# Scratch memory laid out like the attention stacks, with fewer and larger transfers out of it

## The edit

The slots are reordered so that K takes parts 0, 1, 2, 0, 1, 0 and Q takes 0, 0, 0, 1, 1, 2. Scratch memory has the order of the stacks: side (K or Q), parity of the head, eight slots (two unused), rows, tokens. K and Q stacks become one tile, so half a stack is read back by one transfer of 128 partitions by two sides by 2 KB, where it was four transfers of 48 partitions. The two shift rows of a half go in one transfer. The parts are written per parity, five transfers each. The unused slots are read back too, so they are written once at the start, from the freshly set stacks: the SyncE queue waits for the memsets, which now cover K and Q, and issues four transfers, ahead of its first load of x.

```diff
-K_PART = (0, 0, 0, 1, 1, 2)
-Q_PART = (0, 1, 2, 0, 1, 0)
-SLOTS = len(K_PART)
-RUNS = ((0, 3), (3, 2), (5, 1))
-HEAD_ROWS = SLOTS * HD
+K_PART = (0, 1, 2, 0, 1, 0)
+Q_PART = (0, 0, 0, 1, 1, 2)
+RUNS = ((0, 3), (3, 2))
+USED = len(K_PART)
+HEAD_ROWS = USED * HD
 TILE_ROWS = 64
+SLOTS = TILE_ROWS // HD
+PARITY_WRITES = 2 * len(RUNS) + 1
 SHIFT_ROW = HEAD_ROWS
...
         self.minus_half = sb("minus_half", [P, 2, TILES])
-        self.k_stack = [sb(f"k_stack{k}", [P, PAIRS, TOK], BF16) for k in range(2)]
-        self.q_stack = [sb(f"q_stack{k}", [P, PAIRS, TOK], BF16) for k in range(2)]
+        self.stack = [sb(f"stack{k}", [P, 2, PAIRS, TOK], BF16) for k in range(2)]
+        self.k_stack = [t[:, 0, :, :] for t in self.stack]
+        self.q_stack = [t[:, 1, :, :] for t in self.stack]
...
-def prepare(nc, core, w, ctx):
+def prepare(nc, core, w, scratch, ctx):
...
     stacks_set = early.sem("stacks_set")
+    free_slots_written = early.sem("free_slots_written")
     ones_set = early.sem("ones_set")
...
         sp.dma_start(core.rope[:, :, :], w["rope"]).then_inc(load_rope, 16)
+        sp.wait_ge(stacks_set, 3)
+        for side in range(2):
+            for parity in range(2):
+                sp.dma_start(scratch[side, parity, USED:SLOTS, :, :].rearrange("s (d r) n -> (s d) (r n)", r=PAIRS),
+                             core.stack[0][0:(SLOTS - USED) * HD, side, :, :].rearrange("p r n -> p (r n)")
+                             ).then_inc(free_slots_written, 16)
...
         pool.memset(core.zeros[:, :], 0.0).then_inc(stacks_set, 1)
-        for stack in core.k_stack:
-            pool.memset(stack[:, :, :], 1.0).then_inc(stacks_set, 1)
+        for stack in core.stack:
+            pool.memset(stack[:, :, :, :].rearrange("p e r n -> p (e r n)"), 1.0).then_inc(stacks_set, 1)
         pool.wait_ge(stacks_set, 3)
...
             wait_apart(sp, shift_rows_ready, b.number() * 2 + (hf + 1))
+            rows = core.stack[b.odd][SHIFT_ROW:SHIFT_ROW + TILE_ROWS + 1:TILE_ROWS, 1, 4 * hf:4 * hf + 4, :]
+            sp.dma_start(rows.rearrange("q r n -> q (r n)"), shift_rows[hf][:, :]).then_inc(shifted[hf], 16)
+
+        def parts_out(b):
+
             for parity in range(2):
-                row = parity * TILE_ROWS + SHIFT_ROW
-                sp.dma_start(core.q_stack[b.odd][row:row + 1, 4 * hf:4 * hf + 4, :].rearrange("q r n -> q (r n)"),
-                             shift_rows[hf][4 * parity:4 * parity + 4, :]).then_inc(shifted[hf], 16)
+                own = slice(parity * 64, (parity + 1) * 64)
+                split = parts[own, :, :, :]
+                for s, m in RUNS:
+                    to = scratch[:, parity, s:s + m, :, :].rearrange("e s r n -> e r s n")
+                    sp.dma_start(to[0], split[:, 0:m, sides - 1, :]).then_inc(parts_written, 16)
+                    sp.dma_start(to[1], split[:, Q_PART[s]:Q_PART[s] + 1, 0, :].broadcast_to([P // 2, m, TOK])
+                                 ).then_inc(parts_written, 16)
+                k_and_q = split.rearrange("p k e n -> p (k e) n")[:, sides - 1:2 * sides + 1:sides + 1, :]
+                sp.dma_start(scratch[:, parity, USED - 1, :, :].rearrange("e r n -> r e n"), k_and_q
+                             ).then_inc(parts_written, 16)
...
             prs = slice(4 * hf, 4 * hf + 4)
-            for parity in range(2):
-                for side, to in ((0, core.k_stack[b.odd][stack_rows(parity), prs, :]),
-                                 (1, core.q_stack[b.odd][stack_rows(parity), prs, :])):
-                    src = scratch[side, :, parity * 64:(parity + 1) * 64, :].rearrange(
-                        "s (d r) n -> s d r n", r=PAIRS)[:, :, prs, :].rearrange("s d r n -> s d (r n)")
-                    sp.dma_start(to.rearrange("q r n -> q (r n)"), src).then_inc(stacked[hf], 16)
+            src = scratch.rearrange("e a s (d r) n -> e (a s d) r n", r=PAIRS)[:, :, prs, :].rearrange("e p r n -> p e (r n)")
+            sp.dma_start(core.stack[b.odd][:, :, prs, :].rearrange("p e r n -> p e (r n)"), src).then_inc(stacked[hf], 16)
...
-                wait_apart(sp, stacked[0], times(i, 1, n) * 64)
-                wait_apart(sp, stacked[1], times(i, 1, n) * 64)
-                for s, m in RUNS:
-                    k = K_PART[s]
-                    src = parts[:, k:k + 1, sides - 1, :]
-                    if m > 1:
-                        src = src.broadcast_to([P, m, TOK])
-                    sp.dma_start(scratch[0, s:s + m, :, :].rearrange("s r n -> r s n"), src).then_inc(parts_written, 16)
-                    sp.dma_start(scratch[1, s:s + m, :, :].rearrange("s r n -> r s n"),
-                                 parts[:, Q_PART[s]:Q_PART[s] + m, 0, :]).then_inc(parts_written, 16)
-                wait_apart(sp, parts_written, times(i, 2, n) * (32 * len(RUNS)))
+                wait_apart(sp, stacked[0], times(i, 1, n) * 16)
+                wait_apart(sp, stacked[1], times(i, 1, n) * 16)
+                parts_out(b)
+                wait_apart(sp, parts_written, times(i, 2, n) * (32 * PARITY_WRITES))
                 stack_in(b, i, on, 0)
...
-            wait(act, shifted[hf], b.number() * 32)
+            wait(act, shifted[hf], b.number() * 16)
             act.activation(shift_rows[hf][:, :], m0[:, :].bitcast(BF16)[0:half_heads, SHIFTS_AT:SHIFTS_AT + TOK], ACT.Copy).then_inc(shift_rows_ready, 1)
...
                 if s % half_heads == 0:
-                    pe.wait_ge(shifted[s // half_heads], b.number() * 32 + 32)
+                    pe.wait_ge(shifted[s // half_heads], b.number() * 16 + 16)
...
                 if s % half_heads == 0:
-                    pe.wait_ge(stacked[s // half_heads], b.number() * 64 + 64)
+                    pe.wait_ge(stacked[s // half_heads], b.number() * 16 + 16)
...
         late.begin(kind, eng)
-        final("sync", early, stacks_set=3)
+        final("sync", early, free_slots_written=64)
         attn0.at(-2)
...
-    final("sync", attn0, s_in_psum=n * HEADS, stacked0=n * 64, stacked1=n * 64)
+    final("sync", attn0, s_in_psum=n * HEADS, stacked0=n * 16, stacked1=n * 16)
     if kind == "gpsimd":
...
     n = x.shape[0]
-    scratch = nc.dram_tensor("score_parts", (2, SLOTS, P, TOK), BF16, kind="Internal").ap()
+    scratch = nc.dram_tensor("score_parts", (2, 2, SLOTS, P // 2, TOK), BF16, kind="Internal").ap()
     w = dict(weights, x=x)
...
         attn0 = attention(nc, core, 0, (0, 1, 2, 3, 4, 5, 6, 7), scratch, places[0], x_dram=x)
-        early, late = prepare(nc, core, w, places[1])
+        early, late = prepare(nc, core, w, scratch, places[1])
         places[1].close()
         ffn0_ = ffn0(nc, core, attn0, places[2])
         places[0].close()
```

More of the change, by code:

```diff
@@ L666, in split @@
             pool.wait_ge(exact_ready, times(b, 0, n))
-            wait(pool, parts_written, times(b, -1, n) * (32 * len(RUNS)))
+            wait(pool, parts_written, times(b, -1, n) * (32 * PARITY_WRITES))
             pool.tensor_tensor(parts[:, 0, :, :], exact[:, :, :], zeros, op=ALU.add).then_inc(part0_ready, 1)
@@ L726, in take_qk @@
             act.activation(exact[:, 0, :], m1[:, 0:TOK], ACT.Copy).then_inc(qk_taken, 1)
-            wait(act, parts_written, times(b, -1, n) * (32 * len(RUNS)))
+            wait(act, parts_written, times(b, -1, n) * (32 * PARITY_WRITES))
             act.activation(parts[:, 0, 0, :], m1[:, 0:TOK], ACT.Copy).then_inc(part0_ready, 1)
```

## What the kernel has to compute

```python
def reference(...):            # cut to what matters
    x = _layernorm(x + _L0_attn_ref(x, w_qkv, w_out, b_out))
    x = _layernorm(x + _L0_ffn_ref(x, W_fc, ln_w, ln_b, W_proj))
    x = _layernorm(x + _L1_attn_ref(x, ln_g, ln_b, W_kv, W_x, W_xa, W_out))
    x = _layernorm(x + _L1_ffn_ref(x, w_gate, w_up, w_down))
    return x

# _L0_attn_ref
    q = _apply_rope(q, cos_emb, sin_emb)
    k = _apply_rope(k, cos_emb, sin_emb)
    scores = jnp.einsum('bhqd,bhkd->bhqk', q, k) / jnp.sqrt(jnp.asarray(hd, x.dtype))
    attn = jax.nn.softmax(scores, axis=-1)
    out = jnp.einsum('bhqk,bhkd->bhqd', attn, v)
# _L1_attn_ref
    scores = jnp.einsum('bhqd,bhkd->bhqk', qk, qk)
    a1 = jax.nn.softmax(scores, axis=-1)
    a1 = jnp.einsum('gh,bhqk->bgqk', W_x, a1)
    o1 = jnp.einsum('bhij,bhjd->bhid', a1, v)
```

## Where the time went without the edit

| what | value |
|---|---|
| median of 3 runs | 1616.8 us |
| time of the profiled execution, its span | 1622.02 us, 1620.2 us |
| TensorE matmuls busy, mean granted clock | 1536.9 us (95%), 0.967 |
| VectorE, ScalarE, GpSimd busy | 1249.4, 1058.5, 921.5 us |
| first attention, 100 to 600 us: TensorE busy, clock, bytes moved | 472.38 of 500 us, 0.96, 95 GB/s |
| second attention, 800 to 1440 us: the same | 636.57 of 640 us, 1.00, 76 GB/s |
| TensorE (matmuls) waiting for the shift rows, 800 to 1440 us | 0.7 us in total |
| score matmul of L975 (49 rows by 256 columns), median | 271 ns, of 2048 |
| median from issue to landing of a parts transfer | 1.8 to 2.3 us |

### Its profile

How to read it: one execution, slowest core, us unless ns; L and a number is a source line. 1 busy time by engine, 2 the same in 40 slices (tenths; PEclk the granted TensorE clock), 3 DMA queues, 4 the chain that set the end, 5 groups by cost and what they waited for, 6 DMA issues and landing times. The chain is left out here.

```text
span 1620.2 us, 55946 instructions
## 1 busy us (share of the span) xinstructions
PE 1536.9 (95%) x17756; PEld 1134.2 (70%) x17756; DVE 1249.4 (77%) x3472; ACT 1058.5 (65%) x2532; POOL 921.5 (57%) x1065
## 2 busy tenths in 40 slices
PE   4999999999999889996999999999999999998998
PEld 3444444444444357774998888898888888897997
DVE  5778787788888659996787888888888877874666
ACT  0577777677777766673677777777777777774332
POOL 4445444354545125555687777887777887762222
PEclk7899999999999999996999999999999999999999
DMA  7333333333333100002222222222222222210211
GB/s 207 109 99 112 99 105 106 105 94 98 111 105 106 58 23 29 26 29 85 78 83 76 76 73 85 74 82 75 74 75 85 75 80 76 71 42 21 64 61 54
DMA packets 170167, 129.07 MB, mean 80 GB/s; under 512 B 13036, under 2 KB 143224, under 8 KB 170104
## 3 DMA queue, kind: packets, MB, share of 16 engines
q1 hardware_dynamic: 169136, 127.65, 25.4%
q10 hardware_dynamic: 968, 0.60, 0.1%
HBM read 60.56 MB, written 54.53 MB: 71 GB/s over the span
## 5 line engine op out<-in xcount | busy, mean ns | idle before, releaser
L839 DVE TENSOR_REDUCE shifts<-bank 128x2 bf16<-128x512 f32 x1024 | 688.7, 689 | 192.1 <-PE bank L989 186.8
L787 ACT ACTIVATE probs<-bank 128x512 f32<-128x512 f32 x1024 | 576.4, 593 | 135.2 <-PE bank L975 127.7
L937 PE MATMUL bank<-values,probs 64*128 64x129 f32 x8192 | 580.1, 277 | 3.8 <-DVE o_even L807 0.7
L937 PEld LDWEIGHTS bank<-values,probs 64*128 64x128 f32 x8192 | 527.7, 189 | 30.3 <-issue 10.4
L975 PE MATMUL bank<-q_stack,k_stack 49*128 49x256 bf16 x2048 | 387.0, 276 | 28.2 <-DMA q_stack<-shift_rows 26.2
L989 PE MATMUL bank<-k_stack,q_stack 48*128 48x256 bf16 x2048 | 384.8, 279 | 14.8 <-DMA q_stack<-score_parts 8.9
L594 POOL TENSOR_TENSOR values<-mix,v_in 128x1024 f32<-128x1024 f32 x128 | 302.0, 2360 | 0.0
L975 PEld LDWEIGHTS bank<-q_stack,k_stack 49*128 49x128 bf16 x2048 | 158.5, 95 | 156.6 <-issue 76.8
L603 POOL TENSOR_TENSOR o_odd<-o_odd,scaled 128x256 f32<-128x256 f32 x224 | 163.3, 729 | 162.1 <-ACT scaled L710 161.8
L710 ACT ACTIVATE scaled<-bank,recips 128x128 f32<-128x128 f32 x448 | 137.5, 357 | 88.6 <-DVE recips L833 88.6
L989 PEld LDWEIGHTS bank<-k_stack,q_stack 48*128 48x128 bf16 x2048 | 149.1, 96 | 35.9 <-DVE shifts L839 11.9
(11 more groups left out here) (156 smaller groups left out, 2166.7 us busy)
## 6 DMA issues: line engine op xcount, KB each, us to landing
score_parts<-parts SPq DMA_DIRECT2D x128, 192.0 KB, 2.3
k_stack<-score_parts SPq DMA_DIRECT2D x256, 96.0 KB
q_stack<-score_parts SPq DMA_DIRECT2D x256, 96.0 KB
score_parts<-parts SPq DMA_DIRECT2D x128, 128.0 KB, 2.2
score_parts<-parts SPq DMA_DIRECT2D x128, 64.0 KB, 1.8
x_in_f<-x_all SPq DMA_DIRECT2D x64, 128.0 KB, 2.0
x_in<-in_L_attn_x SPq DMA_DIRECT2D x32, 128.0 KB, 3.1
q_stack<-shift_rows SPq DMA_DIRECT2D x256, 2.0 KB
```

The costliest lines, as they stand in the source:

```text
L787: act.activation(probs[:, s % RING, :, :].rearrange("p t n -> p (t n)"), s2[s % 2][:, :], ACT.Exp, scale=scale).then_inc(exp_done, 1)
L839: dve.tensor_reduce(shifts[:, :, hf, col], s1[s % 2][:, :].rearrange("p (t n) -> p t n", t=TILES), op=ALU.max, axis=AX.X, negate=True).the ...
L937: return pe.matmul(pv_bank(h)[:, q * (D + 1):(q + 1) * (D + 1)], probs[rows, h % RING, t, q * P:(q + 1) * P], values[b.odd][rows, t, h, :] ...
```

## Forecast, written ahead of the run

The prediction took TensorE to bound the second attention and its shift-row wait, through the SyncE queue loop, to be the first attention's recoverable loss. Sum: 1616.8 - 22 + 8.5 = about 1603 us; predicted 1604, between 1590 and 1624.

## On the chip

The kernel now needs 1.5% more time.

The changed kernel takes 1639.96 us (median; 1634.39 to 1644.96) where the kernel before takes 1616.81 us on the same chip: a ratio of 1.0152, 95% interval 1.0129 to 1.0176. I had said 1604. It is slower: the interval lies above 1.

What follows compares the result with a forecast made beforehand.

Steps and rivals of the forecast that it cites:

- shorter queue work buys nothing: Second attention: TensorE busy 636.6 us of 640, transfer waits about 1 us, so no gain there from shorter SyncE queue work.
- ten parts transfers "at 0.47 us" each: SyncE queue, both attentions: ten parts transfers instead of six add 4 x 0.5 = +2.0 us ahead of the shift rows.
- A third more stack bytes delay nobody, as the transfers are early: Stack read-back: a third more bytes, for the two unused slots, were to delay nobody; no time was charged.
- The first attention: First attention: nearly all of the 19.3 us shift-row wait goes, with some lost clock; 22 us saved over 32 batches.
- the shift rows would land 1.4 us earlier: First attention, each step: +2.0 us for parts, -2.1 for stack transfers, -1.3 for shifts; shift rows about 1.4 us earlier.
- The start: Kernel start: first load of x issued at 10.8 us instead of 2.24, behind memsets and four transfers; about +8.5 us.
- the case against: Merged transfer and 64-partition writes slower than counted, shift rows no sooner, only the start's loss left: 1626 us; slower overall 0.15.

## Afterwards

### Why the prediction was wrong

**The outcome.** The change cost 23 us (1616.81 to 1639.96 us, ratio 1.0152) because the second attention grew from 704.3 to 737.1 us. Its cause is the issue time of the ten parts transfers, which stand on the SyncE queue between GpSimd's last part and the stack: they take 6.5 us where six took 3.1. With six of the ten issued about 4 us sooner, while the queue was idle, and number, bytes and form of all transfers as in the changed kernel, the second attention took 702.1 us instead of 733.8 and the kernel 1604.29 instead of 1636.99 us.

**The step that failed: "shorter queue work buys nothing" in the second attention, so it was left out of the sum.** TensorE was busy 636.6 of 640 us there, and I read that as room. It says only that little is to be gained, and nothing of what a longer chain costs. The landings in the traces show the chain (medians of 26 steps of the second attention, worked out from the semaphore updates; the last column is the changed kernel with six parts transfers issued sooner):

| us | before | changed | six sooner |
|---|---|---|---|
| first parts issue to the shift rows landed | 10.5 | 11.5 | 11.6 |
| first parts issue to the half stack landed | 10.3 | 12.1 | 12.1 |
| first parts issue to the first score that uses this stack | 11.3 | 12.3 | 15.2 |
| from there to the next first parts issue | 10.8 | 10.8 | 6.9 |
| whole step | 22.1 | 23.0 | 22.1 |

Before, the shift rows landed 0.6 us and the stack 1.0 us ahead of their first use. The changed kernel made the way to the stack 1.8 us longer: 3.5 us more for the parts' issue, 0.3 more for their landing, 1.9 less from the first stack issue to the landed half. TensorE then started 0.1 us after the stack had landed, each step grew by about 1.0 us (0.9 in the median, 1.06 in the mean of all), and 32 of them make the 33 us. When the kernel before wrote ten parts transfers instead of six, with no merged stack transfer to pay for them, the way from the first parts issue to the end of the shift rows' issue took 12.4 us instead of 9.0, the second attention 844.2 us, and the whole kernel 1.131 of its time before.

**A term that was mis-sized: ten parts transfers "at 0.47 us" each.** I took the issue time from transfers of 128 partitions and expected +2.0 us. The new ones, of 64 partitions and with no more bytes, took 0.61 us each, 0.65 from one start to the next: +3.5 us. Halving a transfer did not make its issue cheaper but dearer, in the old layout too (0.61 to 0.66 us for the eight halves of the step looked at). The Trainium skill, page "DMA: Bandwidth & Descriptors", section "Anatomy of one DMA — SWDGE (gpsimd) path", puts the fixed cost of about 2 us, for transfers issued by GpSimd, mostly in the completion and calls descriptor generation small. For the landing the SyncE queue agrees here (64 KB in 2.1 us, 96 KB in 2.3 us); ten issues in a row on one queue are not small here, 6.5 us against one landing of about 2.

**"A third more stack bytes delay nobody, as the transfers are early": they were not early, but their bytes are not the cause.** The merged 512 KB transfer lands 4.0 us after its issue, just before its use, and it is the transfer waited for most often (26 times, 10.7 us in 640). But counted from the first stack issue it lands sooner than the four transfers that it replaces (3.9 us against 5.8). With 192 KB transfers and no unused slots, landing in 3.6 us, the second attention took 744.3 us on another chip: it was no faster, and TensorE then waited 25.0 us for the shift rows behind two stack issues instead of one. By the fit of the same section, which is for GpSimd's path, an estimate for 512 KB is 2.0 + 1.2 = 3.2 us; measured were 4.0.

**The first attention: the size came out, the working did not.** It went from 524.0 to 504.8 us, -19 where I had said -22, with the waits for shift rows in 500 us down from 19.3 to 2.6 us and the granted clock of that window up from 0.96 to 0.99. I had it that the shift rows would land 1.4 us earlier, because less is issued ahead of them. Counted from the first parts issue they landed later, 11.5 us instead of 10.7 (medians). What got shorter is the other part of the loop, from the first shifted score of a step to its first parts issue: 3.8 us instead of 5.1. There stand the second half's stack and shift rows, which take 0.36 and 0.57 us of issue instead of 2.9 and 1.3, and the sum counted no stack issue there. That -19 lies so near -22 is in good part luck.

**The start, and the case against.** The start lost 6.8 us (50.3 to 57.1), where I had said 8.5: the first load of x was issued at 10.44 us, as forecast at 10.8. Without the extra writes the start was 51.2 us. These two terms sum to -12 us; the missing +33 is the second attention. The case that I held against the forecast, transfers that issue slower than their counts say, came true for the parts, but I priced it with the start alone (1616.8 + 8.5 is 1625.3 us, not 1626), as the second attention had no term.

**What stays open.** On another chip the changed kernel was no slower than the kernel before (ratio 0.9998, 0.9976 to 1.0019), because the kernel before takes 1639 us there, and the changed one the same as elsewhere. Which stretch of the kernel before loses the 20 us was not seen in a trace. Its granted clock was lower there, 0.961 in the median of 13 executions against 0.969 on a chip where it took 1622 us; whether that is cause or effect is not shown. So the loss of the second attention is traced from one trace of the kernel before at 1617 us and two at 1622 and 1627, all three near 704 us there, and the whole ratio of 1.0152 holds for one chip.

### What to carry to other kernels

An engine that is 99% busy can stand behind a transfer that lands 1 us or less before its use: before lengthening a chain, measure from its last input to its consumer, in every stage that runs the code. Where an engine waits for the queue in a loop, add up the whole loop, not only what stands ahead of the transfer waited for. A queue that idles before the last input can take the early transfers then. Merging reads at the price of more writes pays only where the chain that sets the pace does not get longer by it.

### What the runs showed of the hardware

- Issue times on the SyncE queue did not follow bytes: 0.36 us for 512 KB (128 partitions, two runs of 2 KB each), 0.38 to 0.54 us for 64 to 192 KB of parts from 128 partitions, 0.61 us for 64 and 96 KB of parts from 64 partitions, 0.69 us for 96 KB into 48 partitions.
- A stall came with a lower clock: with ten parts in the old structure TensorE was busy 526 of 600 us in the second attention, at a granted clock of 0.91 instead of 1.00, and its matmuls of values and probabilities took 286 ns on average instead of 277.
- The same program took 1617 us on one chip and 1639 on another, while the changed one took 1640 and 1637. Taken across the two chips the same change would have read 1.0125 or 1.0008, where on one chip it was 1.0152 and on the other 0.9998.
